# Weight sums moved to another engine, finer signals, a chained maximum and a new order in one slot of a two-layer kernel

## What was changed

There are four parts. The two sums of |w_down| that VectorE took (parts 3 and 4) are taken by ScalarE in slot 1, behind the evacuation of the next x block. The block scaling of a weight row signals after each of its four groups, and VectorE waits for each group and not for all four. The row maximum of |h| is chained: the maxima of the first two chunks are written into two columns behind the row, the third chunk's reduction covers them too, and the separate reduction over three maxima goes. In slot 3, residual(0) and `ms_l` come directly behind the first chunk; of the row maxima of x blocks 5 to 7, two are taken at the end of slot 2 and one behind the second chunk of slot 3.

```diff
--- before.py
+++ after.py
@@ -74,7 +74,6 @@
 
 RESULTS = [(b, 0, H) for b in range(NB - 1)] + [(NB - 1, 0, H // 2), (NB - 1, H // 2, H)]
 DOWN_BY_ACT = (1, 3)
-SUMMED_BY_ACT = 3
 
 
 def build(nc, x, head, w_gate_t, w_up_t, w_down_t, cond_w, w_base_t, b_base,
@@ -223,13 +222,13 @@
         wbt_flat = wbt[:].rearrange("p k c -> p (k c)")
         silu = wbt_flat[:, 0:2 * CHUNKS[0][1]].rearrange("p (i f) -> p i f", i=2)
 
-        hbuf = [raw[0][:, i * F:(i + 1) * F] for i in range(2)]
-        patterns = raw[0][:, 2 * F:4 * F].bitcast(I16)
+        hrow = [raw[0][:, i * (F + NC - 1):(i + 1) * (F + NC - 1)] for i in range(2)]
+        hbuf = [row[:, 0:F] for row in hrow]
+        patterns = raw[0][:, 2 * F + 8:4 * F].bitcast(I16)
         h_i = patterns[:, 0:2 * KF * P].rearrange("p (i f) -> p i f", i=2)
-        h_bits = raw[0][:, 2 * F:4 * F].bitcast(BF16)[:, 0:2 * KF * P].rearrange("p (i f) -> p i f", i=2)
+        h_bits = raw[0][:, 2 * F + 8:4 * F].bitcast(BF16)[:, 0:2 * KF * P].rearrange("p (i f) -> p i f", i=2)
         ht_i = patterns[:, 2 * KF * P:3 * KF * P].rearrange("p (j e) -> p j e", j=KF)
         xt_i = patterns[:, 3 * KF * P:3 * KF * P + 2 * H].rearrange("p (i k e) -> p i k e", i=2, k=KH)
-        hmax = sb("hmax", [P, 2, NC])
         hred = sb("hred", [P, NB])
         harow = sb("harow", [P, NB])
         hrec = sb("hrec", [P, NB])
@@ -302,7 +301,6 @@
         ysilu_done = sem("ysilu_done")
         gate_done = sem("gate_done")
         wsum_done = [sem("gsum_done"), sem("usum_done"), sem("dsum_done")]
-        dsum_dve_done = sem("dsum_dve_done")
         wtot_ps = sem("wtot_ps")
         wtot_read = sem("wtot_read")
         winv_done = sem("winv_done")
@@ -489,8 +487,8 @@
                 act.wait_ge(ld_cond[k], 16)
                 for g in range(KH):
                     c = slice(g * GROUP, (g + 1) * GROUP)
-                    ins = act.activation(cond[:, k, c], cond[:, k, c], ACT.Copy, scale=scl_inv[:, k, g:g + 1])
-                ins.then_inc(condn_done, 1)
+                    act.activation(cond[:, k, c], cond[:, k, c], ACT.Copy,
+                                   scale=scl_inv[:, k, g:g + 1]).then_inc(condn_done, 1)
 
             scaled_weight(0)
 
@@ -686,6 +684,9 @@
                     silu_chunk(1, 2)
                 if 1 <= b < NB - 1:
                     x_evacuate(b + 1)
+                if b == 1:
+                    weight_sum_down(3)
+                    weight_sum_down(4)
                 if b == 0:
                     x_evacuate(1)
                 if b == 2:
@@ -745,8 +746,7 @@
                 if i < 2:
                     pe.wait_ge(wsum_done[i], parts)
                 else:
-                    pe.wait_ge(wsum_done[i], SUMMED_BY_ACT)
-                    pe.wait_ge(dsum_dve_done, parts - SUMMED_BY_ACT)
+                    pe.wait_ge(wsum_done[i], parts)
                 if i == 0:
                     pe.wait_ge(delta_done, KH)
                     pe.wait_ge(iota_done, 5)
@@ -1097,13 +1097,13 @@
 
             def normalise(k):
 
-                dve.wait_ge(condn_done, k + 1)
                 if k < KH - 1:
                     dve.wait_ge(delta_ps, k + 1)
                 else:
                     dve.wait_ge(delta_done, 1)
                 for g in range(KH):
                     c = slice(g * GROUP, (g + 1) * GROUP)
+                    dve.wait_ge(condn_done, KH * k + g + 1)
                     src, inv = (bank_delta[k][:, c], inv_part) if k < KH - 1 else (delta[:, k, c], scl_inv)
                     ins = dve.scalar_tensor_tensor(cond[:, k, c], src, inv[:, k, g:g + 1], cond[:, k, c],
                                                    ALU.mult, ALU.add)
@@ -1302,12 +1302,6 @@
                 ternary(2, tern_d[0:rows, j0:j0 + n, :], raw_down[0:rows, j0:j0 + n, :], 2 * NC + i,
                         rows, rounded_by_act=2 * NC + 1 + DOWN_BY_ACT.index(i) if i in DOWN_BY_ACT else 0)
 
-            def weight_sum_down(i):
-                j0, n, rows = DOWN_PARTS[i]
-                dve.wait_ge(ld_down[i], 16)
-                dve.tensor_reduce(wsum[0:rows, 2, i:i + 1], raw_down[0:rows, j0:j0 + n, :].rearrange("p j h -> p (j h)"),
-                                  AX.X, ALU.add, apply_absolute_value=True).then_inc(dsum_dve_done, 1)
-
             def hidden_chunk(b, c):
                 n = chunk_no(b, c)
                 f0, w = CHUNKS[c]
@@ -1319,11 +1313,14 @@
                 dve.tensor_tensor(hs, bank_u[n % 2][:, 0:w], silu[:, n % 2, 0:w], ALU.mult)\
                     .then_inc(hmul_done, 1)
                 dve.wait_ge(hmul_done, n + 1)
-                link(dve.tensor_reduce(hmax[:, b % 2, c:c + 1], hs, AX.X, ALU.max, apply_absolute_value=True))
+                if c < NC - 1:
+                    row_max, src = hrow[b % 2][:, F + c:F + c + 1], hs
+                else:
+                    row_max, src = hred[:, b:b + 1], hrow[b % 2][:, f0:F + NC - 1]
+                link(dve.tensor_reduce(row_max, src, AX.X, ALU.max, apply_absolute_value=True))
 
             def hidden_scale(b):
                 o = slice(b, b + 1)
-                link(dve.tensor_reduce(hred[:, o], hmax[:, b % 2, :], AX.X, ALU.max))
                 link(dve.tensor_scalar(harow[:, o], hred[:, o], s_u[:, o], EPS, ALU.mult, ALU.max))
                 link(dve.reciprocal(hrec[:, o], harow[:, o]))
                 dve.tensor_scalar(hq[:, o], hrec[:, o], QMAX, s_u[:, o], ALU.mult, ALU.mult)\
@@ -1356,8 +1353,10 @@
                 if b == 2:
                     ternary_down(1)
                 if b == 3:
-                    x_max(5, NB)
                     residual(0)
+                    dve.wait_ge(msh_done, 1)
+                    dve.tensor_tensor(ms_l, bank_ms.rearrange("p (k c) -> p k c", k=KH),
+                                      ms_h.bitcast(F32), ALU.subtract).then_inc(msl_done, 1)
                 if b < NB:
                     hidden_chunk(b, 1)
                 if b >= 4:
@@ -1368,14 +1367,8 @@
                     ternary_down(2)
                     ternary_down(3)
                 if b == 3:
-
-                    dve.wait_ge(msh_done, 1)
-                    dve.tensor_tensor(ms_l, bank_ms.rearrange("p (k c) -> p k c", k=KH),
-                                      ms_h.bitcast(F32), ALU.subtract).then_inc(msl_done, 1)
                     y_safe(2)
-                if b == 1:
-                    weight_sum_down(3)
-                    weight_sum_down(4)
+                    x_max(7, NB)
                 if b < NB:
                     hidden_chunk(b, 2)
                     hidden_scale(b)
@@ -1391,6 +1384,8 @@
                     x_sum(6)
                     x_sum(7)
                     y_mean(2)
+                    x_max(5, 6)
+                    x_max(6, 7)
                 if b == 3:
                     y_reciprocal(2)
                     gates(2)
```

## The program it belongs to

```python
x = x + ffn0(gated(x, length, conv_w), w_gate, w_up, w_down)
x = x + ffn1(linear(x, w_eff), W_base, b_base, lora_A, lora_B, router, prior, active)
# gated:  row means over the valid length, a 5 tap convolution, sigmoid, x * gate
# ffn0:   act_quant(x) @ ternary(w_gate), act_quant(x) @ ternary(w_up), h = silu(gate) * up,
#         act_quant(h) @ ternary(w_down);  ternary(w) = clip(round(w / mean|w|), -1, 1) * mean|w|
# act_quant(h) scales each row by 127 / max|row|
# w_eff:  weight + LoRA delta, divided by a scale for each block of 128, rounded to an 8 entry
#         codebook, scaled back, plus the delta
# ffn1:   base matmul plus 4 routed experts of rank 8, mixed by a softmax
```

## Baseline

| | |
|---|---|
| median of three runs | 153.8 us (153.78 to 153.96) |
| profiled execution, its own time | 153.92 us |
| its span, first to last instruction | 152.1 us |
| TensorE busy over the span | 138.4 us (91%) |
| VectorE busy | 114.1 us (75%) |
| ScalarE busy | 96.1 us (63%) |
| TensorE busy from 50 to 64 us, of 14.00 | 11.05 us |
| TensorE busy from 64 to 78 us, of 14.00 | 10.85 us |
| TensorE busy from 78 to 120 us, of 42.00 | 42.00 us |
| VectorE busy from 50 to 64, 64 to 78, 78 to 120 us | 13.19, 12.70, 33.38 us |

### Profiler output for the unedited kernel

How to read it: one execution, slowest core, us unless ns; L and a number is a source line. 1 busy time by engine, 2 the same in 40 slices (tenths; PEclk the granted TensorE clock), 3 DMA queues, 4 the chain that set the end, 5 groups by cost and what they waited for, 6 DMA issues and landing times.

```text
span 152.1 us, 2134 instructions
## 1 busy us (share of the span) xinstructions
PE 138.4 (91%) x661; PEld 84.7 (56%) x661; DVE 114.1 (75%) x302; ACT 96.1 (63%) x156; POOL 11.0 (7%) x31
## 2 busy tenths in 40 slices
PE   6779999998799967898579999999999999999993
PEld 2256665753356544446234545454576766797792
DVE  2799999989999999999978856998996031035561
ACT  3799998996997975965365659797663403400200
POOL 7000000000000033200004200000000000000000
PEclk9999999999999999999968999999999999999999
DMA  5999999849600430603100905150400000000193
GB/s 172 336 402 421 419 414 404 323 130 396 225 0 0 86 45 5 129 0 69 26 0 0 166 2 107 22 97 2 95 0 4 0 0 0 4 0 0 63 377 112
DMA packets 19486, 19.22 MB, mean 126 GB/s; under 512 B 13474, under 2 KB 13858, under 8 KB 19476
## 3 DMA queue, kind: packets, MB, share of 16 engines
q1 hardware_dynamic: 19476, 19.10, 39.8%
HBM read 13.82 MB, written 2.10 MB: 105 GB/s over the span
## 4 chain that ended last, share of the span: by engine, by line
PE 50%; DVE 27%; ACT 10%; issue 8%; DMA 2%; SPq 0%; ACTq 0%; DVEq 0%
PE bank L971 15%; PE bank L918 12%; ACT tern_d L526 6%; PE bank L881 6%; PE bank L887 6%; DVE hmax L1322 5%; DVE raw_gate L1319 4%; PE bank L929 3%; DVE junk L1158 2%; DMA cond<-in_cond_w 2%; DVE rmax L1208 2%; ACT cond L492 2%; PE bank L978 1%; DVE tern_i L1203 1%; PE bank L863 1%
## 5 line engine op out<-in xcount | busy, mean ns | idle before, releaser
L881 PE MATMUL bank<-tern_g,head_sb 128*128 128x464 bf16 (+1 forms) x96 | 22.6, 357 | 1.0 <-DVE tern_u L1204 0.8
L887 PE MATMUL bank<-tern_u,head_sb 128*128 128x464 bf16 (+1 forms) x96 | 22.5, 357 | 0.6 <-DVE raw_gate L1319 0.6
L918 PE MATMUL bank<-tern_d,delta 128*128 128x512 bf16 (+1 forms) x88 | 22.0, 399 | 0.5 <-DVE tern_d L1204 0.5
L971 PE MATMUL bank<-m_h,fr 128*128 128x512 f32 (+1 forms) x72 | 22.3, 378 | 0.0
L1319 DVE TENSOR_TENSOR raw_gate<-bank,wbt 128x464 f32<-128x464 f32 (+1 forms) x24 | 15.1, 631 | 4.2 <-ACT wbt L624 3.7
L624 ACT ACTIVATE wbt<-bank,s_g 128x464 f32<-128x464 f32 (+1 forms) x24 | 14.9, 633 | 3.4 <-PE bank L881 3.3
L1322 DVE TENSOR_REDUCE hmax<-raw_gate 128x1 f32<-128x464 f32 (+1 forms) x24 | 15.1, 631 | 0.8
L631 ACT ACTIVATE raw_gate<-raw_gate,hq 128x1376 int16<-128x1376 f32 x8 | 11.5, 1438 | 6.5 <-DVE hq L1329 6.5
L918 PEld LDWEIGHTS bank<-tern_d,delta 128*128 128x128 bf16 (+1 forms) x88 | 9.0, 103 | 11.5 <-issue 1.9
L887 PEld LDWEIGHTS bank<-tern_u,head_sb 128*128 128x128 bf16 x96 | 9.3, 98 | 10.0 <-DVE raw_gate L1319 1.2
L796 PE MATMUL bank<-wbt,cond 128*128 128x512 f32 x32 | 14.8, 599 | 0.0
(11 more groups left out here) (177 smaller groups left out, 226.8 us busy)
## 6 DMA issues: line engine op xcount, KB each, us to landing
raw_gate<-in_w_gate_t SPq DMA_DIRECT2D x4, 688.0 KB, 7.4
raw_up<-in_w_up_t SPq DMA_DIRECT2D x4, 688.0 KB, 12.3
xs<-in_x SPq DMA_DIRECT2D x8, 256.0 KB, 13.2
out_x<-xs SPq DMA_DIRECT2D x7, 256.0 KB, 2.2
raw_down<-in_w_down_t SPq DMA_DIRECT2D x2, 768.0 KB, 5.4
cond<-in_cond_w SPq DMA_DIRECT2D x4, 256.0 KB, 4.6
wbt<-in_w_base_t SPq DMA_DIRECT2D x4, 256.0 KB, 9.2
raw_down<-in_w_down_t SPq DMA_DIRECT2D x2, 512.0 KB, 7.6
```

Of the source, the lines that this page charges most:

```text
L881: mm = pe.matmul(bank_g[n % 2][:, 0:w], xq_t[:, b % 2, k, :], tern_g[:, k, f0:f0 + w], start=(k == 0), stop=(k == KH - 1))
L887: mm = pe.matmul(bank_u[n % 2][:, 0:w], xq_t[:, b % 2, k, :], tern_u[:, k, f0:f0 + w], start=(k == 0), stop=(k == KH - 1))
L918: mm = pe.matmul(bank_down[:], h_t[0:rows, b % 2, j, :], tern_d[0:rows, j, :], start=(j == 0), stop=(j == KF - 1))
L971: pe.matmul(bank_y[n_res][:, h0:h1], a[:, b, k, :], m[:, k, h0:h1], start=(n == 0), stop=False)
```

## Measured

Faster: a run takes 1.3% less time than it did.

The changed kernel takes 151.75 us (median of 4 runs, 151.08 to 152.62) against 153.79 us (4 runs, 153.65 to 153.96): the ratio is 0.987, 95% interval 0.983 to 0.991. The profiled execution took 151.42 us.

A forecast was written before the change was run, and what follows sets the result against it. The prediction took TensorE as the bound, full from 78 to 120 us, so how much sooner it gets through slot 3 counts. 0.85 + 0.55 + 1.3 made 2.7 us, giving 151.1 us, range 150.3 to 152.4.

The forecast's parts named there:

- First transposes of slot 3 sooner: Slot 3: TensorE's first x1 transposes start at about 74.4 us, not 77.02; its 2.62 us wait shrinks below 1 us.
- The down product behind that wait: Slot 3, behind the first x1 transposes: the 4.01 us product at a lowered clock may get shorter; no size given.
- Given back at the second transposes: Next x1 transposes need residual(1), only about 1.3 us sooner; TensorE waits about a microsecond there, giving some back.
- Kept to the end because TensorE is full afterwards.: From 78 to 120 us TensorE has no idle time, so the 2.7 us won before stays to the end.
- The terms 0.85 us for sums and maxima, 0.55 and 1.3 us for the new order: Slot 2's end 0.85 us sooner; in slot 3, 0.55 us from fewer maxima before residual(0), 1.3 us from router rows.
- ScalarE takes the sums without delay: Slot 1: ScalarE, idle 1.97 us before the rounding, takes sums of 1.06 us and about half that; rounding starts nearly unchanged.
- Group signals, VectorE 0.9 us sooner: Block scaling: VectorE starts about 0.9 us sooner, but ScalarE's diagonals and scalings stay where they are; counted 0.1 us.
- ScalarE's two sums push everything back: Rival: sums delay slot 2's rounding and silu by 1.6 us, early maxima add 1.2 us; 154.4 us; slower 0.06.

## Afterwards

### Why the prediction was right, and where its reasons were not

The forecast, 151.1 us with a range of 150.3 to 152.4, held: 151.75 us, and 151.58 us on a second chip. The main cause is that VectorE comes 1.7 us sooner to the end of slot 3 (its last operation on the quantisation scales of x blocks 5 to 7 starts at 79.77 us, not 81.50), because the sums of down weights and the short reductions have left it: with the old order of slot 3 but all the rest of the change it still starts at 79.98 us. Two limits stood almost at the same place in the kernel before, at the third gate product of slot 5 (92.58 us): TensorE's own path from the first x1 transposes, and a chain from those scales over the x transposes, the hidden transposes behind them in the queue, and ScalarE's work on both. The change moved both; the chain is now the later one, and starts that product at 90.16 us with TensorE waiting 0.67 us. All that follows takes 59.4 to 59.7 us in every trace. Of the 2.3 us by which ScalarE gets at the hidden rows sooner (86.77 us, not 89.08) the scales give 1.7; the other 0.6 come from the hidden transposes themselves, which took 4.65 us and not 5.25, and why is open.

- **First transposes of slot 3 sooner, forecast 74.4 us, wait under 1 us.** Right: 74.09 us and 0.83 us.
- **The down product behind that wait.** The prediction let it get shorter but counted nothing for it. It ran at the full clock, 2.54 us and not 4.01. The lower clock had followed a stretch in which TensorE was busy for 1.38 of 4 us; two variants with as idle a stretch kept the full clock, so what decides it is open. Filling that wait with unused matmuls in the kernel before made the product short too, and gained 0.5 us: it is a part of the gain, not its cause. Among executions with the full clock throughout, six of the changed kernel took 151.08 to 151.74 us and eight of the kernel before had a median of 153.41 us, so most of the gain is there without the lowered clock.
- **Given back at the second transposes, forecast about a microsecond.** The wait came, 1.14 us for the second residual, but it gave nothing back: the full clock of the down product had brought TensorE further ahead than the forecast knew, and it still started those transposes 3.3 us sooner (2.9 at the first). The forecast's own sum subtracted nothing for this wait either.
- **"Kept to the end because TensorE is full afterwards."** This step failed. TensorE was 3.3 us ahead at the second transposes (81.37 us for 84.68) and 2.4 us ahead at the third gate product of slot 5. TensorE was full in that stretch in the kernel before only because it came late; the chain from the scales lay hidden just behind it (its silu done at about 92.4 us, TensorE there at 92.58). That the number held all the same is in part luck: the sum left out both the shorter down product and what the chain took back. Moving the scales alone ahead of the third hidden chunk of slot 3 in the changed kernel left the first transposes at 74.15 us and took the kernel from 151.58 to 150.70 us.
- **The terms 0.85 us for sums and maxima, 0.55 and 1.3 us for the new order.** Up to the first transposes they held: VectorE finished slot 2 1.20 us sooner, the first residual came another 0.38 and the router's low part another 1.34 us sooner, 2.92 us in all. As shares of the time they were mis-sized, though the total was near (2.7 us forecast, 2.0 and 2.3 measured on two chips). With the order of slot 3 put back alone the kernel took 152.09 us, so the order is worth 0.5 us there, and the other parts 1.8 us. On the kernel before, the order alone gained 0.9 us, the chained maxima 0.7 us and the sums 0.45 us. The likely reason, argued and not shown by a run of its own: the scales stand behind both orders, so what shortens VectorE's work moves both limits, and what reorders it mainly one.
- **ScalarE takes the sums without delay.** Right in the profiled run: the rounding of block 1 started at 58.33 us, 58.68 before, and VectorE waited 0.94 us for the total. It is not free in all runs: with the sums moved alone, a run with a lowered clock in slot 2 had VectorE wait 2.02 us, and the ten runs spread from 152.51 to 153.99 us.
- **Group signals, VectorE 0.9 us sooner, counted as 0.1 us and left out of the sum.** The count was near, the reason wrong: VectorE's first normalisation did not start sooner at all (6.34 us, 6.29 before), and the signals alone gave 153.89 us against 153.99. The normalisation also waits for TensorE's first delta product in program order; that this is what holds it fits the trace but was not tried.
- **ScalarE's two sums push everything back, 154.4 us.** It did not happen: no part of the change made the kernel slower by itself (ratios of 0.995 to 0.999), and VectorE was through slot 2 sooner in spite of its wait for their total.

The limits need each other: moving the scales ahead in the kernel before, with nothing else, gave 153.88 us against 153.92, and runs from 152.61 to 154.79 us. In the profiled run the first transposes still started at 77.01 us, the clock stayed full in slot 3, the gate product had no wait, and it took 152.61 us; that the slower runs are those with the lowered clock in slot 3 was not seen in a trace of that variant.

### What to carry to other kernels

When an engine that had no idle time is brought forward, look for the chain that ended just behind it: a stretch in which an engine is full says nothing of how much slack the others had. Follow one instruction late in the pipeline through all variants; if the time behind it is constant, everything is decided ahead of it, and its wait names the next thing to move. Here that was a group of small vector operations that released transfers: put ahead of a longer piece of work, it made the fastest kernel of this study (150.7 us, 150.5 us with unused matmuls in an idle stretch).

### What had not been expected of the hardware

- The same hidden transposes (128 x 1376, 2 bytes) took between 3.7 and 5.25 us from issue to evacuation in traces in which ScalarE waited for them. Where the queue's issue of them lasted 1.4 us they took 4.5 to 5.25 us, where it lasted 1.7, 1.8 and 2.6 us they took 3.7, 4.1 and 4.3 us. Holding back the next x transposes changed nothing (4.72 against 4.65 us). What sets it stays open; it accounts for two thirds of the 1.05 us by which they landed sooner with the new order alone.
- Two sets of transposes issued about 1.3 us apart do not always land alike: in one trace of the changed kernel the x transposes were ready after 2.4 us and the hidden ones after 4.65, in another the x transposes after 4.0 us.
- The lowered clock came at other places than in the first profile. With the sums moved alone it came at 55 us behind an idle stretch of 1.32 us. Such a stretch of 1.1 to 1.3 us lies in slot 1 of both kernels too, and their profiled executions kept the full clock behind it; in the first three groups 42 of 50 runs of the kernel before had a mean granted clock under 0.995, with a median of 153.92 us against 153.41 us for the other eight.
